# A decoder layer on one core: the opening stage rebuilt around three weight chunks and a third raw buffer

## The chip, the cores and the metric

The kernel runs on one core of one Trainium2 chip. A core has five engines, each with its own stream of instructions: TensorE (PE) for matmuls and transposes, VectorE (DVE), ScalarE (ACT), GpSimd (POOL) and SyncE (SP), which here only issues transfers. They meet through semaphores: an instruction can wait until a counter has reached a constant and can raise a counter when it is done. An engine works through its stream in order, so whatever stands behind a waiting instruction waits as well. Transfers (DMAs) are issued from SP's stream and from ACT's; those issued from one engine form one queue. The metric is the device time of one execution in microseconds (us), as the median of several runs.

## The reference, cut to what matters

`reference(x, ctx_1024, ...)` is one pre-norm decoder layer on x of shape 4 x 512 x 512, in float32. Batch by batch it computes

- a grouped attention of 32 heads on the normalised x (weights `w_qkv`, `w_out`), whose output is added to x;
- a selective state-space branch on the context (512 x 256): a projection by `in_proj_w`, a causal convolution of four taps, SiLU (`u`), a projection to 16 values `dt_lo` and to 16 rows each of B and C (`x_proj_w`), `delta = softplus(dt_proj_w dt_lo + bias)`, and the scan over time `state = state * exp(delta * A) + delta * u * B`, `y = sum over the 16 states of state * C`, plus `D * u`, gated by SiLU of the attention's normalised output;
- a second attention of 16 heads with rotary position codes (weights wq, wk, wv, wo, 512 x 2048), and a mixture of four experts of which each token takes two (`we1`, `we2`).

The weights of the second attention and of the experts are 24 arrays of 128 x 2048 floats here. These are the chunks of this document.

## The kernel before, in words

**Stages.** `run` (line 444) writes the streams of all engines for one stage, and `fresh` (line 438) puts a barrier of all engines with a clearing of the semaphores between two stages. The stages are: the opening (`alone`), a first stage (`first`) without the second attention, and four blocks (`attend`), one for each batch, in which the second attention and the experts of one batch run beside the first attention and the scan of the next. The change lies in the opening and in the first stage. A stage ends when every engine has come to the end of its stream; SP's stream ends with waits for the transfers that must have landed.

**Chunks in two halves.** Every float32 weight is used as the sum of two bfloat16 halves, so that a product is three bfloat16 matmuls (`pe3`, line 420). A chunk is loaded from HBM into a raw buffer (`raw_in`, line 1241), ACT copies it to bfloat16 (`chunk_hi`, line 1253, one instruction of 2048 columns or two of 1024), the remainder is formed (`chunk_lo`: on POOL as two subtractions of 1024 columns, line 1639; or on PE by an identity matmul less the high half, `split`, line 1020, copied out by ACT, line 1268), and both halves are written to an HBM array `pair_d` (`pair_out`, line 1245), from which the four blocks load them. The tile `pair` has four slots: slots 0 and 1 take the halves of chunk m by turns (`NPAIR`, 2), and slots 2 and 3 serve as the two raw buffers (`NRAW`, 2). `NCH_ALONE` (line 187) says how many of the 24 chunks the opening makes, 4 before; the first stage makes the other 20: five beside the projections, and one at every second step j from 0 to 28 of its attention loop (`SPLIT_AT`, line 192). Of the first stage's chunks the first ten (`SPLIT_PE`) get their low half from PE, the others from POOL one step later.

**The opening's work** is three things side by side: the front of the state-space branch for the first batch (`in_project`, `conv`, `silu`, `x_project`, `steps_in`, `dt_project`, `steps_raw`, `softplus`, `deltas`); the normalised, transposed features of x (`x_stats` to `norm_rows`, `to_features`, `features_next`); and the weights `in_w`, `w_qkv` and `w_out` in halves (`stage_hi` on ACT, `stage_lo` on DVE), beside the chunks. ACT's order is written out by hand at lines 1372 to 1413, POOL's at 1698 to 1702, DVE's at 2010 to 2027, PE's at 951 to 956, and SP's at 621 to 634 and 699 to 704. ACT begins when four transfers counted on `front_in` have landed: `in_w`, the parameters, `xpw` and the identity. On POOL `context_lo` comes first and then `chunk_lo` of each chunk as its high half is there. The softplus is an Exp and a Ln of 2048 columns, each behind a table load; the state matrix `nega` is one more Exp, placed last but for chunk 3.

**The first stage's start.** ACT issues two raw chunks and the rows B and C of state 0 (`load_b`, `load_c`, read from `xd_d`, where the opening's SP has put them), then makes the decays of scan unit 0 (`decays`, line 1296), the copy of row C (`c_copy`), and the projection's evictions (`parts`). POOL first sets constants (`ones`, line 1704: the tiles `vaug` and `kst`), then multiplies `du` by row B (`inputs`, line 1672), which DVE scans (`scan`, line 1872); POOL adds the product to `ys` (`add_product`). A stage has 32 scan units, handed from POOL to DVE and back. In the first stage ten of them run beside the five `parts`, and 22 in the attention loop, where DVE also takes a maximum of every score row (line 2174), and after each eight steps hands the maxima on (`split_maxima`, lines 2143 to 2159, then SP's `maxima`), for which PE's next score columns wait.

Of the kernel before, what the change touches and what calls it, by code (L numbers as in the profile page):

```python
# [30 lines left out]
P = 128  # L31
# [155 lines left out]
NCH_ALONE = 4  # L187
# [27 lines left out]
SEMS = """const_in x_in be2_in raw_in0 raw_in1 front_in qkv_in stage_hi stage_lo stk_out0 stk_out1 stk_out2 stk_out3 stk_out4 stk_in0 stk_in1  # L215
# [24 lines left out]
def build(nc, x, ctx_t, w_qkv, w_out, in_w, xp_w, dt_w, params, bias_rows, be2, chunks, ident, causal,  # L240
          rope, out):
    with ExitStack() as ctx:
# [199 lines left out]
        def run(b, scan_beside, nxt, front, alone=False):  # L442
# [11 lines left out]

            def raw_part(m, i, n):


                raw = raw_at(m)
# [6 lines left out]
            def pair_part(m, half, i, n):  # L465

                to = pair[:, m % NPAIR, half]
# [33 lines left out]
            if alone:  # L501
                place([("fx", k) for k in range(KC)], (0, 1))
# [40 lines left out]
            with nc.Block() as block:  # L543
# [19 lines left out]
                def _(sp):  # L563
# [154 lines left out]
                def _(pe):  # L718
# [232 lines left out]
                    if alone:  # L951
                        in_project()
                        to_features(ROWS_X)
# [108 lines left out]
                    if between:  # L1062
# [39 lines left out]
                        pe.wait_ge(s_["ones"], 2)  # L1102
# [84 lines left out]
                def _(act):  # L1187
# [33 lines left out]
                    def softplus():  # L1221
# [3 lines left out]
                        nc.scalar.activation(spa, spa, ACT.Exp, scale=-1.0).then_inc(*own.one())  # L1225
                        act.wait_ge(*own.now())
# [14 lines left out]
                    def raw_in(m):  # L1241
                        kind, i, _ = CHUNKS[mine[m]]
                        nc.scalar.dma_start(raw_at(m), chunks[CHUNK_ROW[kind] + i]).then_inc(s_[f"raw_in{m % NRAW}"], 16)

                    def pair_out(m):
# [4 lines left out]
                        nc.scalar.dma_start(pair_d[mine[m]], pair[:, m % NPAIR]).then_inc(s_[f"pair_out{m % NPAIR}"], 16)  # L1250

                    def chunk_hi(m):


                        act.wait_ge(s_[f"raw_in{m % NRAW}"], 16 * (m // NRAW + 1))
                        if m >= NPAIR:
# [4 lines left out]
                        else:  # L1261
                            nc.scalar.activation(pair[:, m % NPAIR, 0], raw_at(m), ACT.Copy).then_inc(s_["ch_hi"], 1)
                        if m:
# [41 lines left out]
                    def c_copy(step, early):  # L1305

                        for n, i in enumerate(scans[step]):
                            if i % NU == 0 and (n == 0) == early:
                                s = i // NU
                                act.wait_ge(s_[f"c_in{s % 2}"], 16 * (s // 2 + 1))  # L1310
# [61 lines left out]
                    if alone:  # L1372
                        act.wait_ge(s_["front_in"], 64)
# [6 lines left out]
                        silu(0)  # L1380
                        chunk_hi(0)
                        for e in range(2, EC):
                            pad_in(e)
                            silu(e - 1)
                        act.wait_ge(s_["qkv_in"], 16)
                        stage_hi(1)
                        silu(EC - 1)
# [3 lines left out]
                        chunk_hi(2)  # L1391
# [917 lines left out]
```

## Time and profile before

| | us |
|---|---|
| median of the three runs shown | 2644.95 (2644.4 to 2647.83) |
| the profiled execution | 2647.14 |
| its span, first to last instruction | 2645.4 |
| busy: PE, DVE, ACT, POOL | 2228.4, 1773.0, 1279.3, 1017.3 |

The profiled execution took 2647.14 us, of which the span is 2645.4 us and 1.7 us lie around it; it is 2.2 us above the median of the runs. In the rows below, a timeline line gives the start in us from the span's start, the time taken, engine and line, the operation with the tiles that it writes and reads, and in brackets the idle time ahead of it with what ended it. Lines of merged instructions (x4) give the time from the first one's start to the last one's end. ACTq and SPq are the parts of an engine that issue transfers. A transfer's time to landing is counted from its issue. The tile `region` holds most working arrays, so the line number tells what an instruction does.

### The profile page before, as it was taken

The page shows a single profiled execution, that of the slowest core. Times are in us where ns is not written, and L with a number is a line of the kernel's source. Part 1 is how long each engine was busy: PE and PEld are TensorE (multiplying, and loading weights), DVE is VectorE, ACT ScalarE, POOL GpSimd, SP SyncE. Part 2 cuts the span into 40 slices and gives each one's busy share as a digit, 9 for nine tenths or more (in the row PEclk, how much of TensorE's full clock was granted, in tenths as well). Part 3 has the DMA queues.
Part 4 walks back from the last instruction along what each step waited for, and adds up shares of the span by engine and source line. Part 5 has one row for each costly group of instructions (what it writes and reads, how often), then busy time and mean ns, then how long its engine had stood idle before and what let it go on. Part 6 is the DMA issues. An engine that isn't in the chain of part 4 may idle for free. (4 is left out here: it accounts for less than half of the span.)

```text
span 2645.4 us, 28589 instructions
## 1 busy us (share of the span) xinstructions
PE 2228.4 (84%) x9976; PEld 1003.1 (38%) x9976; DVE 1773.0 (67%) x2613; ACT 1279.3 (48%) x2222; POOL 1017.3 (38%) x468
## 2 busy tenths in 40 slices
PE   3557657799988888899988888899988888899989
PEld 1222112455543223355543223355543223455544
DVE  5668886898874654898874654898874664544431
ACT  5445554476642554466642454466642454243421
POOL 2667872386631011387641011387642011100021
PEclk7677678899988999899998999899997999899989
DMA  5575531544424102444424102444424102423211
GB/s 192 174 212 202 176 112 33 181 141 126 128 60 80 45 12 86 133 143 126 127 63 86 45 9 85 127 142 131 127 65 90 45 17 72 123 83 100 90 60 64
DMA packets 94847, 272.06 MB, mean 103 GB/s; under 512 B 15008, under 2 KB 31904, under 8 KB 75504
## 3 DMA queue, kind: packets, MB, share of 16 engines
q1 hardware_dynamic: 69360, 186.33, 25.2%
q10 hardware_dynamic: 25344, 83.90, 9.7%
q8 instruction: 81, 1.33, 0.2%
q14 instruction: 62, 0.51, 0.1%
HBM read 190.35 MB, written 41.68 MB: 88 GB/s over the span
## 5 line engine op out<-in xcount | busy, mean ns | idle before, releaser
L2174 DVE TENSOR_REDUCE nm<-PS 128x1 f32<-128x512 f32 x512 | 333.3, 682 | 205.5 <-PE PS L1069 204.1
L1680 POOL TENSOR_TENSOR region<-region 128x1024 f32<-128x1024 f32 x128 | 395.8, 3093 | 72.9 <-DVE region L1864 34.5
L1669 POOL TENSOR_TENSOR ys<-ys,region 128x1024 f32<-128x1024 f32 x128 | 323.1, 2524 | 222.0 <-DVE region L1882 222.0
L1561 ACT ACTIVATE region<-PS 128x1024 f32<-128x1024 f32 x256 | 258.1, 1022 | 234.8 <-PE PS L1080 230.3
L423 PE MATMUL PS<-ht,pair 128*128 128x512 bf16 x768 | 300.7, 392 | 68.7 <-PEq L440 27.2
L424 PE MATMUL PS<-ht,pair 128*128 128x512 bf16 x768 | 300.2, 391 | 0.0
L425 PE MATMUL PS<-ht,pair 128*128 128x512 bf16 x768 | 299.9, 390 | 0.0
L1069 PE MATMUL PS<-region 96*128 96x512 bf16 x512 | 215.5, 428 | 85.6 <-DVE nm L2174 83.4
L1878 DVE TENSOR_TENSOR_SCAN region<-region 128x1024 f32<-128x1024 f32 x96 | 278.6, 2902 | 5.8 <-POOL region L1680 5.8
L1080 PE MATMUL PS<-region 99*128 99x512 bf16 x512 | 205.2, 421 | 38.4 <-ACT region L1561 36.6
L1334 ACT ACTIVATE region<-PS 128x512 f32<-128x512 f32 (+1 forms) x192 | 101.0, 526 | 236.0 <-PE PS L831 229.1
L423 PE MATMUL PS<-pair,region 128*128 128x512 bf16 x512 | 198.2, 387 | 15.0 <-ACT region L1350 12.3
L424 PE MATMUL PS<-pair,region 128*128 128x512 bf16 x512 | 197.4, 386 | 0.0
L425 PE MATMUL PS<-pair,region 128*128 128x512 bf16 x512 | 196.6, 384 | 0.0
L858 PE MATMUL PS<-region 128*128 128x512 f32 (+3 forms) x512 | 163.4, 465 | 8.0 <-ACT region L1467 6.3
L843 PE MATMUL PS<-region 128*128 128x128 f32 (+3 forms) x512 | 170.0, 454 | 0.0
L1729 POOL TENSOR_TENSOR hid<-hid,region 128x512 f32<-128x512 f32 x16 | 20.7, 1293 | 379.6 <-DVE region L1828 269.2
L1695 POOL TENSOR_TENSOR region<-region 128x512 bf16<-128x512 f32 x64 | 72.5, 1152 | 237.4 <-ACT region L1367 237.3
L1069 PEld LDWEIGHTS PS<-region 96*128 96x128 bf16 x512 | 51.6, 101 | 285.1 <-DVE nm L2174 198.8
L1882 DVE TENSOR_TENSOR region<-region,PS 128x1024 f32<-128x1024 f32 x128 | 156.3, 1221 | 4.4
L1688 POOL TENSOR_TENSOR region<-region 128x512 bf16<-128x512 f32 x24 | 27.7, 1155 | 336.9 <-ACT region L1534 336.9
L1096 PE MATMUL PS<-region 128*32 128x512 f32 x1024 | 152.9, 673 | 1.1 <-ACT region L1561 1.1
(227 smaller groups left out, 4202.0 us busy)
## 6 DMA issues: line engine op xcount, KB each, us to landing
pair<-pair_d SPq DMA_DIRECT2D x96, 1024.0 KB, 5.1
region<-xd_d ACTq DMA_DIRECT2D x128, 256.0 KB, 3.8
region<-region SPq DMA_DIRECT2D x256, 128.0 KB, 2.8
pair<-chunks ACTq DMA_DIRECT2D x24, 1024.0 KB, 7.7
pair_d<-pair ACTq DMA_DIRECT2D x24, 1024.0 KB, 4.8
region<-stk_d SPq DMA_DIRECT2D x120, 128.0 KB, 5.7
stk_d<-region SPq DMA_DIRECT2D x20, 384.0 KB, 3.2
xt<-x SPq DMA_DIRECT2D x4, 1024.0 KB, 5.9
```

Of the source, the lines that this page charges most:

```text
L423: nc.tensor.matmul(dst, l(0), r(0), start=start, stop=False)
L424: nc.tensor.matmul(dst, l(0), r(1), start=False, stop=False)
L425: return nc.tensor.matmul(dst, l(1), r(0), start=False, stop=stop)
L843: nc.tensor.matmul(dst, qr[:, h % 2, 0, P * t:P * (t + 1)], qr[:, h % 2, 1, 0:P * (t + 1)], start=True, stop=False)
L858: last = nc.tensor.matmul(PS[:, 7, P * kt:S], vp[:, g % 2, kt, P * hh:P * (hh + 1)], pt[:, at + P * kt:at + S], start=kt == 0, stop=kt == ...
L1069: nc.tensor.matmul(dst, qstack(c)[0:KM, h, P * t:P * (t + 1)], kst[0:KM, (HPC * c + h) // R1], start=True, stop=True).then_inc(*A.one())
L1080: last = nc.tensor.matmul(dst[:, r], kst[0:KM + 3, g, P * kt:P * (kt + 1)], qstack(c)[0:KM + 3, R1 * g + 2 * r2 + r - HPC * c], start=True ...
L1561: nc.scalar.activation(pt1[:, n % 2, q - 1:q + 1], src, ACT.Exp, scale=SCALE1).then_inc(*Bf.one())
L1669: nc.gpsimd.tensor_tensor(y, y, mem.bx[:, i % 2], ALU.add).then_inc(s_["y_acc"], 1)
L1680: nc.gpsimd.tensor_tensor(mem.bx[:, i % 2], mem.du[:, NE * u:NE * (u + 1)], mem.bb[:, s % 2].unsqueeze(1).to_broadcast([P, NE, S]), ALU.mu ...
L1878: nc.vector.tensor_tensor_scan(flat, mem.da[:, i % 2].rearrange("p e n -> p (e n)"), flat, 0.0, ALU.mult, ALU.add).then_inc(*own.one())
L2174: nc.vector.tensor_reduce(nm1[:, c % 2, i:i + 1], src, AX.X, ALU.max, negate=True).then_inc(*Af.one())
```

## The change

Two parts belong together.

*In the opening.* Three chunks instead of four, all three raw loads issued at once: the third raw buffer is a new place in `region` (`raw_third`), the third pair takes slot 2 of `pair`, and therefore waits until chunk 0's low half is done. The order on each engine is new. SP counts `in_w` alone and moves x ahead of `xpw`. ACT starts on `in_w`, makes `w_qkv`'s high half and the features before the SiLUs, which it does after the four `pad_in`, and takes chunk 2's high half ahead of `steps_in`; `w_out`'s high half and two small copies also come ahead of `steps_in`, and `nega`'s Exp sits inside the softplus. The writing out of a pair (`pair_out`) is no longer tied to the next `chunk_hi`. PE's transposes of x use four banks instead of two. POOL sets the first stage's ones at the beginning, and starts on the chunks' low halves when all four convolutions are done. DVE does `w_out`'s low half ahead of the deltas.

*In the first stage.* Rows B and C of state 0 are loaded by the opening's SP, which waits for them; the ones are there. It makes 21 chunks, so that one more is made at step j = 30, with its low half on POOL at step 31.

```diff
-NCH_ALONE = 4
+NCH_ALONE = 3
...
+        raw_third, _ = carve(at_gf - 2304, [CH])
...
+                return raw_third if alone and m == NRAW else raw_at(m)
...
+                return pair[:, NPAIR if alone and m == NPAIR else m % NPAIR]
...
-                place([("fx", k) for k in range(KC)], (0, 1))
+                place([("fx", k) for k in range(KC)], (0, 1, 6, 7))
...
# SP, opening
-                        sp.dma_start(inw_st[0], inw_st[1]).then_inc(s_["front_in"], 16)
+                        sp.dma_start(inw_st[0], inw_st[1]).then_inc(s_["inw_in"], 16)
                         sp.dma_start(cxf, ctx_t[front]).then_inc(s_["ctx_in"], 16)
+                        sp.dma_start(identf[:], ident).then_inc(s_["front_in"], 16)
                         sp.dma_start(par[:], params).then_inc(s_["front_in"], 16)
+                        sp.dma_start(xt[:], x[0]).then_inc(s_["x_in"], 16)
                         sp.dma_start(xpw[:], xp_w).then_inc(s_["front_in"], 16)
-                        sp.dma_start(identf[:], ident).then_inc(s_["front_in"], 16)
-                        sp.dma_start(xt[:], x[0]).then_inc(s_["x_in"], 16)
...
+                    if alone:
+                        sp.wait_ge(s_["stage_lo"], 2)
+                        sp.dma_start(mem_first.bb[:, 0], xd_d[0:1].to_broadcast([P, S])).then_inc(s_["b_in0"], 16)
+                        sp.dma_start(mem_first.cb, xd_d[DS:DS + 1].to_broadcast([P, S])).then_inc(s_["c_in0"], 16)
+                        sp.wait_ge(s_["b_in0"], 16)
+                        sp.wait_ge(s_["c_in0"], 16)
...
# PE, opening
                         in_project()
+                        pe.wait_ge(s_["front_in"], 48)
                         to_features(ROWS_X)
...
# ACT, softplus
                         nc.scalar.activation(spa, spa, ACT.Exp, scale=-1.0).then_inc(*own.one())
+                        if alone:
+                            nc.scalar.activation(nega[:], col("a_log", 0, EC * DS), ACT.Exp).then_inc(s_["stage_hi"], 1)
...
# ACT, chunk_hi
-                        if m >= NPAIR:
+                        if alone and m == NPAIR:
+                            act.wait_ge(s_["ch_lo"], 2)
+                        elif m >= NPAIR:
...
# ACT, opening, the new order
+                        act.wait_ge(s_["inw_in"], 16)
                         stage_hi(0)
                         context()
-                        for m in range(NRAW):
+                        for m in range(NRAW + 1):
                             raw_in(m)
+                        act.wait_ge(s_["front_in"], 48)
                         pad_in(0)
                         pad_in(1)
...
                         act.wait_ge(s_["qkv_in"], 16)
                         stage_hi(1)
+                        pad_in(2)
                         features_next()
+                        pad_in(3)
+                        silu(0)
+                        silu(1)
+                        chunk_hi(0)
+                        silu(2)
+                        act.wait_ge(s_["const_in"], 64)
+                        nc.scalar.activation(identb[:], identf[:], ACT.Copy).then_inc(*own.one())
+                        nc.scalar.activation(causb[:], causf, ACT.Copy).then_inc(*own.one())
+                        silu(3)
                         chunk_hi(1)
+                        stage_hi(2)
+                        pair_out(0)
...
+                        chunk_hi(2)
                         steps_in()
                         for e in range(EC):
                             steps_raw(e)
+                        pair_out(1)
                         softplus()
+                        pair_out(2)
...
# ACT, first stage
                         for m in range(NRAW):
                             raw_in(m)
-                        load_b(0)
-                        load_c(0)
...
# POOL, opening
+                    if alone:
+                        ones()
+                        context_lo()
+                        pool.wait_ge(s_["conv_done"], EC)
+                        for m in range(NCH_ALONE):
+                            chunk_lo(m)
+                        return
...
# POOL, first stage
-                        ones()
...
# DVE, opening
                         stage_lo(1)
                         features_next()
+                        dve.wait_ge(s_["u_done"], EC)
                         through(0)
+                        stage_lo(2)
                         deltas()
-                        stage_lo(2)
```

## Rows read from the trace of the kernel before

**Rows 1.** Busy time by engine in two stretches, with PEclk, DMA share, GB/s.

```profile
0.00:78.50 78.50, 21.44 (x56) 8.34 (x56) 36.82 (x60) 39.61 (x49) 19.79 (x13) 0.68 0.49 187
168.00:400.00 232.00, 152.54 (x480) 37.41 (x480) 188.47 (x208) 120.75 (x145) 169.46 (x66) 0.74 0.47 164
```

**Rows 2.** ACT's timeline, the end of the opening and the first stage's start.

```profile
43.18 0.59 ACT L1232 ACTIVATE region<-PS 48x512 f32<-48x512 f32 x1 [3.23 <-PE PS L790]
...
53.90 1.28 ACT L1225 ACT_TABLE_LOAD   x1
...
58.42 2.00 ACT L1227 ACTIVATE region<-region,par 128x2048 f32<-128x2048 f32 x1
...
66.74 1.04 ACT L1259 ACTIVATE pair<-pair 128x1024 bf16<-128x1024 f32 x1
...
73.03 0.33 ACTq L1250 DMA_DIRECT2D pair_d<-pair  x1
...
80.66 1.33 ACT L1302 ACTIVATE hid<-region,nega 128x511 f32<-128x511 f32 x2 [11.93 <-issue]
...
89.19 0.67 ACT L1493 ACTIVATE region<-PS,par 128x512 f32<-128x512 f32 x1
```

**Rows 3.** POOL's timeline: chunk halves, ones and scan inputs, 68 to 260.

```profile
68.81 4.20 POOL L1642 TENSOR_TENSOR pair<-pair 128x1024 bf16<-128x1024 f32 x2 [16.93 <-ACT pair L1260]
78.57 0.52 POOL L1706 MEMSET region<- 128x512 f32 x1 [5.57 <-POOLq L440]
...
87.83 4.64 POOL L1680 TENSOR_TENSOR region<-region 128x1024 f32<-128x1024 f32 x2 [5.17 <-DMA region<-xd_d]
...
253.80 6.20 POOL L1642 TENSOR_TENSOR pair<-pair 128x1024 bf16<-128x1024 f32 x2
```

**Rows 4.** DMA issues, 66 to 78.5: count, KB, us to landing.

```profile
pair_d<-pair ACTq DMA_DIRECT2D x1, 1024.0 KB, 3.9
```

**Rows 5.** DVE's timeline, the opening.

```profile
16.01 0.54 DVE L1848 TENSOR_SCALAR region<-region,par 128x512 f32<-128x512 f32 x1
...
18.82 0.54 DVE L1848 TENSOR_SCALAR region<-region,par 128x512 f32<-128x512 f32 x1
...
31.44 3.36 DVE L2010 TENSOR_TENSOR wqkv<-region,wqkv 128x3072 bf16<-128x3072 f32 x1 [0.53 <-ACT wqkv L1370]
...
60.45 2.50 DVE L1860 TENSOR_TENSOR region<-region 128x512 f32<-128x512 f32 x4 [20.02 <-ACT region L1227]
62.87 2.49 DVE L1864 TENSOR_TENSOR region<-region 128x512 f32<-128x512 f32 x4
```

**Rows 6.** PE's timeline, the opening's last matmuls and the first stage's projection.

```profile
37.35 5.79 PE L790 MATMUL PS<-region,xpw 128*48 128x512 f32 x8
43.87 1.95 PE L798 MATMUL PS<-region 16*128 16x512 f32 x4 [0.73 <-ACT region L1232]
48.81 3.77 PE L798 MATMUL PS<-region 16*128 16x512 f32 x4 [2.99 <-ACT region L1219]
...
83.19 0.22 PE L423 MATMUL PS<-wqkv,ht 128*128 128x128 bf16 x1
```

**Rows 7.** DMA issues of the opening and the first stage's start, 0 to 130.

```profile
region<-w_out SPq DMA_DIRECT2D x1, 1024.0 KB, 17.4
```

**Rows 8.** DVE's timeline, the first stage's first scan, and inside its attention loop.

```profile
90.63 2.40 DVE L2073 TENSOR_TENSOR region<-region 128x512 f32<-128x512 f32 x1 [11.49 <-ACT region L1496]
92.95 2.28 DVE L1878 TENSOR_TENSOR_SCAN region<-hid,region 128x1024 f32<-128x1024 f32 x1
...
96.40 0.69 DVE L2078 TENSOR_TENSOR region<-region 128x512 bf16<-128x512 f32 x1
...
255.28 2.80 DVE L1878 TENSOR_TENSOR_SCAN region<-hid,region 128x1024 f32<-128x1024 f32 x1
...
330.37 2.33 DVE L2156 TENSOR_TENSOR region<-region 32x128 f32<-32x128 f32 x1
...
391.49 0.28 DVE L2156 TENSOR_TENSOR region<-region 32x128 f32<-32x128 f32 x1
```

More of the change, by code:

```diff
@@ L453, in run, with row_loads, raw_slot, raw_sem @@
             dl_out, du_out = (mem_first.dl, mem_first.du) if alone else (mem_later.dl, mem_later.du)
+            def row_loads(s):
+                return s // 2 + 1 - (first and s % 2 == 0)
+            def raw_slot(m):
+                return raw_third if alone and m == NRAW else raw_at(m)
+            def raw_sem(m):
+                return s_["raw_in2"] if alone and m == NRAW else s_[f"raw_in{m % NRAW}"]
+            def pair_slot(m):
+                return pair[:, NPAIR if alone and m == NPAIR else m % NPAIR]
             def raw_part(m, i, n):
-                raw = raw_at(m)
+                raw = raw_slot(m)
                 if CHUNKS[mine[m]][0] != "qk":
@@ L465, in pair_part @@
             def pair_part(m, half, i, n):
-                to = pair[:, m % NPAIR, half]
+                to = pair_slot(m)[:, half]
                 if CHUNKS[mine[m]][0] != "qk":
@@ L1101, in _ @@
                         pe.wait_ge(s_["a_free"], a_pos["v1", 0] + 1)
-                        pe.wait_ge(s_["ones"], 2)
+                        if attend:
+                            pe.wait_ge(s_["ones"], 2)
                         for j in range(JCOLS + NCOLS + 1):
@@ L1242, in raw_in @@
                         kind, i, _ = CHUNKS[mine[m]]
-                        nc.scalar.dma_start(raw_at(m), chunks[CHUNK_ROW[kind] + i]).then_inc(s_[f"raw_in{m % NRAW}"], 16)
+                        nc.scalar.dma_start(raw_slot(m), chunks[CHUNK_ROW[kind] + i]).then_inc(raw_sem(m), 16)
                     def pair_out(m):
@@ L1261, in chunk_hi @@
                         else:
-                            nc.scalar.activation(pair[:, m % NPAIR, 0], raw_at(m), ACT.Copy).then_inc(s_["ch_hi"], 1)
-                        if m:
+                            nc.scalar.activation(pair_slot(m)[:, 0], raw_slot(m), ACT.Copy).then_inc(s_["ch_hi"], 1)
+                        if m and not alone:
                             pair_out(m - 1)
@@ L1309, in c_copy @@
                                 s = i // NU
-                                act.wait_ge(s_[f"c_in{s % 2}"], 16 * (s // 2 + 1))
+                                if s or not first:
+                                    act.wait_ge(s_[f"c_in{s % 2}"], 16 * row_loads(s))
                                 if i:
@@ new lines, in _ @@
+                        chunk_hi(0)
[4 more added lines that the diff above has]
+                        silu(3)
+                        chunk_hi(1)
+                        stage_hi(2)
+                        pair_out(0)
+                        for m in range(NRAW + 1, NCH_ALONE):
+                            act.wait_ge(s_["ch_lo"], 2 * (m - NRAW + 1))
+                            raw_in(m)
@@ L1399, in _ @@
+                        for m in range(3, NCH_ALONE):
+                            chunk_hi(m)
                         nc.scalar.activation(ropet[:, 0], ropet[:, 0], ACT.Copy, scale=SCALE2 ** 0.5).then_inc(*own.one())
@@ L1408, in _ @@
                                                      ACT.Copy).then_inc(*own.one())
-                        nc.scalar.activation(nega[:], col("a_log", 0, EC * DS), ACT.Exp).then_inc(s_["stage_hi"], 1)
                         for m in range(3, NCH_ALONE):
-                            chunk_hi(m)
-                        pair_out(NCH_ALONE - 1)
+                            pair_out(m)
                         return
@@ L1676, in inputs @@
                                 add_product(i - 2)
-                            pool.wait_ge(s_[f"b_in{s % 2}"], 16 * (s // 2 + 1))
+                            if s or not first:
+                                pool.wait_ge(s_[f"b_in{s % 2}"], 16 * row_loads(s))
                             if i >= 2:
@@ L1696, in expert_lo @@
                                                     ALU.subtract).then_inc(s_["hm_lo"], 1)
-                    if alone:
-                        context_lo()
-                        for m in range(NCH_ALONE):
-                            chunk_lo(m)
-                        return
                     def ones():
```

18 lines of the change are left out of this document (3 added, 15 removed).

## The prediction

> **What bounds the kernel now.** I first read busy time by engine over stretches, to see what kind of stage the change touches. In the 78.5 us of the opening no engine is busy for more than about half: ACT 39.6, DVE 36.8, PE 21.4 and POOL 19.8 us [rows 1]. A stage like that is bound by a chain of waits, so I next read the engines' timelines backwards from its end. The first stage's first instruction is POOL's memset at 78.57 [rows 3]. Before it, ACT issues the writing out of chunk 3's pair at 73.03 [rows 2], which lands 3.9 us later [rows 4], at 76.93; so the last landing to the next stage is 1.64 us of barrier. The write waited for POOL's two halves (68.81, 4.20 us) [rows 3], these for ACT's halves of chunk 3 at 66.74 [rows 2], and those only for their turn in ACT's stream: they stand behind the softplus and some small copies. So chunk 3, which needs nothing from the branch beside it, sets the end. The branch itself is done earlier: DVE's deltas begin at 60.45 and end at 65.36 [rows 5].
>
> Last I read the first stage's start. POOL has its inputs only at 87.83, having waited 5.17 us for the row transfers; ACT's first eviction is at 89.19, and DVE's first scan at 92.95, 14.4 us after the barrier [rows 2, 3, 8]. From there the scan units pass between POOL and DVE in a steady rhythm.
>
> **The opening, step by step.** With chunk 3 gone, I look for what is late next. DVE's order up to the convolutions is unchanged: the first begins at 16.01 and one takes 2.81 us (16.01 to 18.82) when nothing disturbs it [rows 5]. The moves ahead of it (ACT starts on `in_w` alone, x ahead of `xpw`) can shift x's arrival by a few tenths, which I cost at nothing. Since POOL now holds back, all four run undisturbed: 16.0 + 4 x 2.81 = 27.25 us. ACT's last SiLU and so `u` come at about 28, PE's `x_project` (5.79 us) [rows 6] at about 34. Ahead of that SiLU ACT waits for the constants. In the kernel before, `w_out`, the last of them, lands 17.4 us after an issue at about 5.9 [rows 7], at 23.3; one more megabyte delays it by at most the 3.9 us of [rows 4], to 27.2, which is in time.
>
> Then two engines want the same thing. At 27.25 DVE goes on with `w_qkv`'s low half (3.36 us) [rows 5], and POOL starts chunk 0's low half (4.20 us alone) [rows 3]. The trace shows that such pairs take turns, instruction by instruction: POOL's halves at 253.80 take 6.20 us, while DVE's scan at 255.28 takes 2.80 us where 2.28 is usual [rows 3, 8]. The scan begins to run when POOL's first half ends, and POOL's second half when the scan ends. So I add them: 27.25 + 3.36 + 4.20 = 34.8 us, whichever comes first. ACT, which by then has done chunk 1's high half and `w_out`'s, stops at `pair_out(0)` for exactly this. Then comes chunk 2's high half, two instructions as at 66.74, 2.0 us [rows 2]: 36.8. It stands ahead of `steps_in` (0.59) [rows 2], which is at 37.4, although `x_project` was there at 34.
>
> *A rule beside this.* The Trainium skill's page "SBUF — State Buffer", section "Who interferes with whom", states that VectorE and GpSimd share a port pair which one instruction holds to its end, and that a tensor_tensor with both inputs in SBUF contends with GpSimd's reads. It speaks against starting POOL where DVE has such work. By POOL's row alone the chain would stand at 34.6 instead of 37.4; by the rule, as by the rows, at 37.4.
>
> The branch goes on as before. Two `dt_project` matmuls take 1.95 us at PE's higher clock and 3.77 at the lower [rows 6]; PE idles some 3 us before them as it did before 48.81, so I take the slow value for the first bank. From `steps_in`'s end to the last of the eight evictions that makes about 6.9 us (5.8 if PE is fast, 7.4 if it stays slow): 44.3. The softplus took from 53.90 to 60.42 [rows 2], 6.5 us; `nega`'s Exp adds 0.25, its own table load is gone: 51.05. The deltas are 2.50 + 2.49 with a small overlap, 4.9, and `nega`'s negation 0.2 [rows 5]: 56.15. With 1.64 us of barrier the first stage starts at 57.8 instead of 78.57: **20.8 us less**.
>
> What is costed at nothing there is hidden by the softplus. DVE's `w_out` half moves from behind the deltas to ahead of them; POOL's remaining four halves and DVE's other work take turns until about 45 to 48, before the deltas' start at 51. If that cover went, each further turn would cost 2.1 us. The last `pair_out` is issued at about 48 and lands by 53. SP waits for `xd`, `stage_lo(1)` and the row loads of state 0; these are issued at about 40 and land within 6. POOL's ones (0.5 us and a longer memset) lie where it waited for the context. The third raw load delays only transfers used later.
>
> **The first stage's start.** The raw loads, the decays and the copy of row C no longer wait for rows. PE's first bank is ready 83.19 - 78.57 = 4.6 us after the barrier [rows 6]. ACT's decays (1.33 us) [rows 2] now need an Exp table load (1.28 us) ahead of them, since the opening's last function is a Ln; with the copy this still ends near 4. From the eviction at 89.19 to the scan at 92.95 are 3.76 us, of which DVE's subtraction at 90.63 lost 2.40 - 0.69 = 1.7 to POOL [rows 2, 8]; POOL has finished its inputs (4.64 us) [rows 3] by then. So the first scan is at 4.7 + 2.05 = 6.75 us after the barrier instead of 14.4: **7.6 us less**. Row loads of state 1 and the chunks then follow the same rhythm, so I carry this through.
>
> **The added chunk.** Through step 29 the chunks fall as before. At j = 30 ACT gets 1.9 us of copy, most of which lies in its waits, and at 31 POOL 4.20 us, 6.20 with turns. Close by, DVE hands over the last score maxima. In such a handover an instruction of 0.28 us took 2.33 beside POOL's halves (330.37 against 391.49; two more lost as much or less) [rows 8], and PE waits for it. No row has the chunk at that place: free is one end, 8 us (POOL 6.2 and ACT 1.9, all on the path) the other. I take two lost turns, 2 x 2.05 = **4.1 us**, as it is nearest to that handover.
>
> **Sum.** 20.8 + 7.6 - 4.1 = 24.3 us off the profiled execution's 2647.1 would give 2622.8; it lies 2.2 us above the median. Off the median, 2644.95, it gives 2620.7; I say 2621.
>
> **The rivals.** *No turns where I count them*: POOL and DVE do not collide in the opening and the added chunk is free. Then `steps_in` is bound by PE at about 35 and the start by 55.4; 2644.95 - 23.2 - 7.6 = 2614. For it: the two may fall on either side of each other. Against it: the slow halves at 253.80 [rows 3].
>
> *The early start is given back*: the 7.6 us vanish in the attention loop, because its turns fall otherwise or a transfer holds a step. 2621 + 7.6 = 2628. For it: in 168 to 400 POOL is busy 169 and DVE 188 of 232 us [rows 1], so turns are frequent. Against it: nothing in the loop is timed from outside the stage.
>
> *Nothing of the opening is gained*: the waits for the row loads or `pair_out` reach as far as chunk 3 did. 2644.95 - 7.6 + 4.1 = 2641.5. Against it: each of those has 3 us or more of slack.
>
> *Slower*: PE's clock in the attention loop falls. From 168 to 400 PE is busy 152.5 us at a granted clock of 0.74 of full speed [rows 1], a mixture of its two levels, 1.2 and 2.4 GHz; PE there works in short groups between waits, and the groups shift. At a mean of 0.60 the same work takes 152.5 x (0.74/0.60 - 1) = 36 us more: 2657, if all of it is on the path. It decides below 0.74 x 152.5 / (152.5 + 24.3) = 0.64. Against it: the loop's groups stay the same.
>
> The Trainium skill's page "TensorE: Matmul & The Clock Gate", section "A second HAM failure mode: psum-queue depth-cycling", tells of that: PE idling briefly between groups of matmuls swings between the levels. The row's 0.74 agrees that it does so here.
>
> **How the numbers follow.** My forecast has 0.61, no turns 0.17, given back 0.16 (together faster, 0.94), nothing gained 0.02, slower 0.04. The range takes in the first three with their bounds: below, 2614 less 4 for an earlier start (evictions at 5.8, x early); above, 2628 with the chunk's dear end, 4 more: 2610 to 2632. A difference of 0.2%, 5.3 us, is about what a measurement of this kernel can tell from none. Faster 0.94, same 0.02, slower 0.04.
>
> **What would show it.** The barrier's end at about 58, with DVE's deltas last before it; POOL's first chunk half and `w_qkv`'s low half one behind the other near 27 to 35; ACT waiting there for POOL; the first scan 6 to 7 us after the barrier; an added POOL pair next to the last handover. I would be wrong if the deltas wait on DVE itself, if the first stage after its start is not as long as before but for some 4 us, or if the four blocks' length changes.

## The result, and the profile after

The changed kernel takes 2617.26 us (median of four runs, 2617.1 to 2617.61) against 2644.68 us for the kernel before (four runs beside them): a ratio of 0.9896, 95% interval 0.9884 to 0.9908, so 24 to 31 us less. The forecast was 2621. The profiled execution took 2617.11 us, with a span of 2614.8. I read its opening from the end again, first ACT's timeline. These lines answer to [rows 2].

```profile
16.37 2.77 ACT L1400 ACTIVATE wqkv<-region 128x3072 bf16<-128x3072 f32 x1 [1.32 <-DMA region<-w_qkv]
...
35.46 0.34 ACTq L1277 DMA_DIRECT2D pair_d<-pair  x1
35.90 1.06 ACT L1288 ACTIVATE pair<-region 128x1024 bf16<-128x1024 f32 x1 [3.36 <-POOL pair L1678]
...
37.80 0.57 ACT L1259 ACTIVATE region<-PS 48x512 f32<-48x512 f32 x1
40.52 0.69 ACT L1243 ACTIVATE region<-PS,par 128x512 f32<-128x512 f32 x1 [2.14 <-PE PS L821]
...
46.94 1.28 ACT L1250 ACT_TABLE_LOAD   x1
...
51.60 2.00 ACT L1254 ACTIVATE region<-region,par 128x2048 f32<-128x2048 f32 x1
...
60.14 0.83 ACTq L1270 DMA_DIRECT2D pair<-chunks  x2
61.00 1.28 ACT L1331 ACT_TABLE_LOAD   x1 [4.76 <-PEq L441]
...
65.49 0.69 ACT L1529 ACTIVATE region<-PS,par 128x512 f32<-128x512 f32 x1 [1.38 <-PE PS L426]
```

The reader is to see four things: ACT held for 3.36 us by POOL's first chunk, with `steps_in` behind it at 37.80; the first eviction waiting 2.14 us for PE; the softplus beginning at 46.94; and the first stage's first instruction at 60.14, where it was 78.57. DVE's timeline of the changed kernel [rows 5, 8]:

```profile
16.73 0.54 DVE L1885 TENSOR_SCALAR region<-region,par 128x512 f32<-128x512 f32 x1
...
28.00 3.35 DVE L2047 TENSOR_TENSOR wqkv<-region,wqkv 128x3072 bf16<-128x3072 f32 x1
...
33.67 8.84 DVE L1906 TENSOR_SCALAR ys<-region,par 128x512 f32<-128x512 f32 x4
42.43 4.21 DVE L2047 TENSOR_TENSOR wout<-region,wout 128x2048 bf16<-128x2048 f32 x1
...
53.63 2.50 DVE L1897 TENSOR_TENSOR region<-region 128x512 f32<-128x512 f32 x4 [7.00 <-ACT region L1254]
56.05 2.49 DVE L1901 TENSOR_TENSOR region<-region 128x512 f32<-128x512 f32 x4
58.46 0.18 DVE L2065 TENSOR_SCALAR nega<-nega 128x64 f32<-128x64 f32 x1
...
67.56 2.28 DVE L1915 TENSOR_TENSOR_SCAN region<-hid,region 128x1024 f32<-128x1024 f32 x1
```

The deltas are last before the barrier, as predicted, and they wait for the softplus and not for DVE itself: 7.00 us of idle time lie ahead of them. The first scan is 67.56 - 60.14 = 7.42 us after the barrier, where it was 14.38. POOL's timeline of the changed kernel [rows 3], the last line from the attention loop:

```profile
28.17 11.79 POOL L1678 TENSOR_TENSOR pair<-pair 128x1024 bf16<-128x1024 f32 x4 [19.11 <-DVE region L1890]
39.92 4.56 POOL L1678 TENSOR_TENSOR pair<-region,pair 128x1024 bf16<-128x1024 f32 x2
60.16 4.65 POOL L1717 TENSOR_TENSOR region<-region 128x1024 f32<-128x1024 f32 x2 [15.67 <-POOLq L441]
...
358.51 4.20 POOL L1678 TENSOR_TENSOR pair<-pair 128x1024 bf16<-128x1024 f32 x2
```

Four halves in 11.79 us, where two alone took 4.20 [rows 3]: the 3.4 us beyond 8.40 are nearly all DVE's `w_qkv` half. The added chunk in the loop, at 358.51, took POOL 4.20 us, as if alone; but a DVE instruction of the last handover waited for it. DVE's timeline of the changed kernel there [rows 8]:

```profile
360.74 2.11 DVE L2194 TENSOR_TENSOR region<-region 32x128 f32<-32x128 f32 x1
362.88 2.28 DVE L2197 CAST region<-region 32x128 bf16<-32x128 f32 x1
```

The first of them is the one that took 0.28 us at 391.49 before; the second had lost its turn before too, as the same timeline of the kernel before shows:

```profile
391.80 2.25 DVE L2159 CAST region<-region 32x128 bf16<-32x128 f32 x1
```

PE's timeline of the changed kernel [rows 6]:

```profile
28.98 4.95 PE L813 MATMUL PS<-region,xpw 128*48 128x512 f32 x8 [10.06 <-ACT region L1238]
38.48 7.14 PE L821 MATMUL PS<-region 16*128 16x512 f32 x8 [4.55 <-ACT region L1259]
```

All eight lines of `dt_project` (each of its four matmuls leaves two in the profile), 7.14 us, ran at or near the lower clock's pace (3.77 for four in [rows 6]), behind 4.55 us in which PE had nothing to do. The windows view of the changed kernel has TensorE's granted clock, as a share of full speed, third from the end; 0.50 is the lower level, 1.2 GHz:

```profile
34.00:40.00 6.00, 1.52 (x2) 0.79 (x3) 6.00 (x3) 2.48 (x3) 6.00 (x4) 0.88 0.47 186
40.00:48.00 8.00, 5.62 (x7) 1.33 (x5) 6.63 (x3) 6.12 (x9) 4.49 (x2) 0.50 0.50 147
```

**Where the time went.** Each profile divides into the opening, the way to the first scan, the 16 units from there to the 17th scan, the rest of the first stage, and the four blocks behind it. The starts are those of the scans and of each stage's first transfers; the two last columns come from later runs of the same two kernels (below).

| us | before | changed | before again (e11) | changed again (e7) |
|---|---|---|---|---|
| opening | 78.57 | 60.14 | 78.48 | 59.82 |
| barrier to first scan | 14.38 | 7.42 | 14.50 | 6.85 |
| first to 17th scan | 149.91 | 145.00 | 147.44 | 147.32 |
| 17th scan to the stage's end | 243.53 | 244.08 | 243.33 | 244.05 |
| the rest of the span | 2159.01 | 2158.16 | 2158.95 | 2158.16 |
| span | 2645.4 | 2614.8 | 2642.7 | 2616.2 |

The first pair of columns differs by 30.6 us, the second by 26.5. The odd line is the third: 4.9 us less in one pair and 0.1 in the other.

### The profile page after: what moved, and what is told of

The parts are those of the page before. It is cut to its first block and busy times, and to the rows that moved or that the text cites. A ratio compares the mean times of both kernels' runs of the same rounds, so it can differ in the third digit from the quotient of the medians.

```text
span 2614.8 us, 28422 instructions
## 1 busy us (share of the span) xinstructions
PE 2201.6 (84%) x9807; PEld 999.9 (38%) x9976; DVE 1778.2 (68%) x2613; ACT 1279.2 (49%) x2222; POOL 1025.2 (39%) x468
## 5 line engine op out<-in xcount | busy, mean ns | idle before, releaser
L425 PE MATMUL PS<-ht,pair 128*128 128x512 bf16 x755 | 294.8, 390 | 33.9 <-PEq L441 22.9
L424 PE MATMUL PS<-ht,pair 128*128 128x512 bf16 x728 | 284.2, 390 | 40.6 <-ACT region L1380 23.5
L426 PE MATMUL PS<-ht,pair 128*128 128x512 bf16 x751 | 292.5, 389 | 0.7
L425 PE MATMUL PS<-pair,region 128*128 128x512 bf16 x505 | 195.4, 387 | 3.5 <-issue 0.7
L426 PE MATMUL PS<-pair,region 128*128 128x512 bf16 x507 | 195.2, 385 | 0.4
L424 PE MATMUL PS<-pair,region 128*128 128x512 bf16 x461 | 178.9, 388 | 15.6 <-ACT region L1380 12.4
```

What stands on the lines that cost most here:

```text
L424: nc.tensor.matmul(dst, l(0), r(0), start=start, stop=False)
L425: nc.tensor.matmul(dst, l(0), r(1), start=False, stop=False)
L426: return nc.tensor.matmul(dst, l(1), r(0), start=False, stop=stop)
```

## The experiments

My theory: the opening's end moved by 18.4 us because chunk 3 is gone from it and the branch's chain is shorter; the first scan's 7 us are the early rows and ones; both reach the end of the stage. The rivals: one of the two is given back, or the order of chunk kinds in the loop brought the unexpected 5 us. Each diff is against the changed kernel unless it says otherwise.

**e1_four_chunks: the fourth chunk back in the opening.**

```diff
-NCH_ALONE = 3
+NCH_ALONE = 4
```

> The changed kernel with four chunks in the opening again, all else as changed. Theory A (chunk 3 ends the opening; the loop's extra gain of 5 us is a matter of when things fall, not of which chunk falls where): chunk 3's high half comes after the softplus near 54, its low half near 56 to 61 in turns with the deltas, its write lands near 65, so the first stage starts at about 66 instead of 60.1, and is some 1.7 us shorter than the 396.5 us it takes now: about 2621.5 us. Rival K (the extra 5 us come from the other kinds of chunks that PE splits in the loop): the first stage is 5 us longer as well, about 400 us, and the time about 2626.

Measured: 2629.59 us, ratio 0.9945 (0.9930 to 0.9960), above both expected times; the first stage began at 70.46 and was 396.64 us long, where the changed kernel has 396.50. From the 17th scan to the end it took 243.36 us, as in the kernel before, and from the first to the 17th scan 146.88 us. With e2 below, which has the other chunks in the old order and 147.05 us there, this speaks against the chunk kinds: the 5 us did not come from which chunks the loop makes. The start was 4.5 us later than expected. ACT's timeline of this kernel shows why:

```profile
39.67 0.33 ACTq L1270 DMA_DIRECT2D pair<-chunks  x1
40.10 1.06 ACT L1288 ACTIVATE pair<-region 128x1024 bf16<-128x1024 f32 x1 [7.88 <-POOL pair L1678]
```

The fourth raw load waits in ACT's stream for POOL's second chunk, 7.88 us, and `steps_in` behind it comes at 42.01. So this run adds a wait as well as a chunk, and its 12.3 us are no clean price of the chunk.

**e2_before_three: three chunks in the kernel before, nothing else.**

```diff
-NCH_ALONE = 4
+NCH_ALONE = 3
```

> The kernel before with three chunks in the opening, nothing else changed. Theory A: with chunk 3 gone the old order ends with the write of chunk 2, landing near 70, so the first stage starts at about 71.5 instead of 78.6, and is 1.7 us longer than its 407.8 us: about 2639.5 us. Rival K: the first stage is about 5 us shorter by the shifted kinds, about 404.5 us, and the time about 2634.5. If the opening's end does not move, chunk 3 was not what ended it.

Measured: 2636.01 us, ratio 0.9967 (0.9954 to 0.9980), the first stage from 70.12. Chunk 3 was last, and without it the old order can start 8.5 us earlier; the other 10 of the 18.4 us are the new order's. The time fell between the two expected, 2639.5 and 2634.5. Both had been reckoned from the first profile of the kernel before, with its 149.91 us to the 17th scan, where this run has 147.05.

**e3_rows_late: rows B and C of state 0 loaded in the first stage again.** The ones stay in the opening.

```diff
-                return s // 2 + 1 - (first and s % 2 == 0)
+                return s // 2 + 1
...
                         for m in range(NRAW):
                             raw_in(m)
+                        load_b(0)
+                        load_c(0)
...
```

> The changed kernel, but rows B and C of state 0 are loaded in the first stage again, as before; the ones stay in the opening. Theory A: the first scan is again about 14 us after the barrier instead of 7.4, the opening is as now, and the first stage is 7 us longer, about 403.5 us: 2624 us. Rival G (the early start is given back in the loop): the first stage keeps about 396.5 us, 2617. If the loop's extra 5 us hang on when it starts, up to 408 us and 2629.

Measured: 2625.97 us, ratio 0.9930 (0.9911 to 0.9946), with the barrier at 60.30 as in the changed kernel. POOL's timeline of this kernel:

```profile
70.09 4.65 POOL L1711 TENSOR_TENSOR region<-region 128x1024 f32<-128x1024 f32 x2 [25.49 <-DMA region<-xd_d]
```

POOL has its inputs 9.8 us after the barrier, where the changed kernel has them at once; the first scan is 14.91 us after it, and the kernel ends 8.7 us later than the changed one (8.1 later than in e7), for 7.5 us at the scan; 7 had been expected. The early start is not given back; the rival falls.

**e4_steps_first: `steps_in` ahead of the wait for POOL.**

```diff
                         stage_hi(2)
+                        steps_in()
                         pair_out(0)
...
                         chunk_hi(2)
-                        steps_in()
```

> The changed kernel with steps_in ahead of pair_out(0) and chunk 2's high half on ACT. Theory A (POOL's turns with DVE hold ACT, and with it steps_in): steps_in goes from 37.8 to about 34.3, right behind x_project, the dt_project matmuls run beside chunk 2's high half and at the higher clock, the evictions end near 42 to 43 instead of 46.9, and the first stage starts near 56: 4 us less, about 2613 us. Rival: the opening is bound by POOL's chunks or the writes behind them, and the start stays within 1 us of 60.1: 2617.

Measured: 2614.75 us, ratio 0.9887 (0.9873 to 0.9902); `steps_in` at 34.02 and the first stage from 56.12 instead of 60.14. PE's timeline of this kernel:

```profile
34.71 1.95 PE L821 MATMUL PS<-region 16*128 16x512 f32 x4 [0.73 <-ACT region L1259]
38.36 3.23 PE L821 MATMUL PS<-region 16*128 16x512 f32 x4 [1.70 <-ACT region L1244]
```

The windows view of this kernel has TensorE's granted clock beside the first four:

```profile
34.50:38.30 3.80, 1.95 (x4) 0.66 (x4) 3.80 (x3) 3.26 (x6) 3.80 (x3) 1.00 0.77 287
```

With 0.73 us of idle time ahead of them instead of 4.55, the first four lines take 1.95 us at a clock of 1.00, where the changed kernel had 0.50. ACT's hold was therefore on the path, and it costs twice: by the wait, and by the clock that PE has after it. Of the 4.0 us at the barrier 2.5 are seen at the end (3.1 against e7); from the first to the 17th scan this profile has 147.16 us.

**e5_qkv_lo_later: DVE's `w_qkv` half behind the features and the products, so that POOL goes first.**

```diff
-                        stage_lo(1)
                         features_next()
                         dve.wait_ge(s_["u_done"], EC)
                         through(0)
+                        stage_lo(1)
                         stage_lo(2)
```

> The changed kernel, ACT's order untouched, but on DVE w_qkv's low half goes behind the features and the D u products, so that it no longer meets POOL's first chunk half. Theory A (the turns with DVE put chunk 0's low half at 35.4, and ACT's stop for it holds steps_in): POOL's two halves of chunk 0 end near 32.5, steps_in comes at about 35 instead of 37.8, and the first stage starts near 57 instead of 60.1: about 2614 us. Rival (no turns: POOL is simply slow there, or ACT is held by something else): steps_in and the start stay within 0.5 us, 2617.

Measured: 2614.89 us, ratio 0.9886 (0.9871 to 0.9900), but four runs from 2610.69 to 2619.2, and the profile is of the longest. ACT's timeline in it has the `w_qkv` load late:

```profile
20.80 2.76 ACT L1400 ACTIVATE wqkv<-region 128x3072 bf16<-128x3072 f32 x1 [5.86 <-DMA region<-w_qkv]
```

That is 20.80 us instead of 16.37, with the same issues in the same order, and all that follows is late. The profile says nothing on the question.

**e6_before_shifted: the kernel before, with a second write of `xd_d` at the end of the opening.** It computes the same and only shifts the first stage.

```diff
                         sp.wait_ge(s_[f"pair_out{k}"], 16 * len(mine[k::NPAIR]))
+                    if alone:
+                        sp.dma_start(xd_d, xd[DR:DR + 2 * DS]).then_inc(s_["xd_out"], 16)
+                        sp.wait_ge(s_["xd_out"], 32)
```

> The kernel before, with one more small write at the opening's end (the same 64 KB once more, for which SP waits), which shifts the first stage by about 2.2 us and changes nothing in it. Theory P (the 64.5 us from the 11th to the 17th scan of the kernel before, 60.5 to 61.5 in all the others, are a matter of how PE's clock happens to fall there): the stage's length moves, to 404 to 407 us, and that stretch to some 61 us; the whole takes 2645 to 2648. Rival F (the stretch is fixed by the order of instructions): 407.8 us and 64.5 us again, 2648.

Measured: 2644.3 us, just below the 2645 to 2648 expected, ratio 0.9999 (0.9990 to 1.0009), the first stage from 80.27 and 405.16 us long; from the first to the 17th scan 147.33 us, where the first profile of before has 149.91, and from the 11th 61.57, where it has 64.47. So the order of instructions does not fix the longer figures; whether the shift or the single execution makes the difference is for e11.

**e7_changed_again: the changed kernel unaltered.**

> The changed kernel once more, unaltered, to be measured beside the next one: 2617 us, a first stage of 396.5 us.

Measured: 2617.86 us, ratio 0.9897 (0.9882 to 0.9912); its profile is the last column of the table: 147.32 instead of 145.00 us to the 17th scan, and a first stage of 398.22 us instead of the 396.5 expected.

**e8_halves: e4, with the softplus's Ln and the deltas in two halves, and `nega`'s negation ahead of the deltas.**

```diff
+                            for e in range(0, EC, 2):
+                                nc.scalar.activation(spa[:, e:e + 2], spa[:, e:e + 2], ACT.Ln,
+                                                     bias=col("one", 0)).then_inc(s_["sp_log"], 1)
+                            return
...
+                            for h in range(0, EC, 2):
+                                dve.wait_ge(s_["sp_log"], h // 2 + 1)
...
-                        deltas()
                         dve.wait_ge(s_["stage_hi"], len(stages) + 1)
                         nc.vector.tensor_scalar(nega[:], nega[:], -1.0, None, ALU.mult).then_inc(*own.one())
+                        deltas()
```

> The version with steps_in first (expected and found to start the first stage near 56), and the softplus's Ln in two halves, so that the deltas of the first two tiles run beside the second half, with nega's negation ahead of them. Theory: the chain after the evictions is softplus, deltas, negation, barrier; 2.5 us of deltas less about 1 for the added instruction and 0.2 of negation leave the start at 54 to 54.7, 2 us earlier, and the time 4 to 6 us below the changed kernel: 2611 to 2613. Rival: the last write of a pair (issued near 46, landing near 50 to 51) or SP's rows end the opening then, and it stays near 56: 2614.5.

Measured: 2614.11 us, ratio 0.9882 (0.9867 to 0.9897), 3.75 us below e7_changed_again, which ran beside it; 2611 to 2613 was expected. The first stage began at 55.60, only 0.5 us ahead of e4's; the evictions ended 0.4 us later than there. DVE's timeline of this kernel has the deltas:

```profile
49.19 1.29 DVE L1904 TENSOR_TENSOR region<-region 128x512 f32<-128x512 f32 x2 [2.27 <-ACT region L1256]
50.40 1.28 DVE L1908 TENSOR_TENSOR region<-region 128x512 f32<-128x512 f32 x2
51.60 1.28 DVE L1904 TENSOR_TENSOR region<-region 128x512 f32<-128x512 f32 x2
52.81 1.28 DVE L1908 TENSOR_TENSOR region<-region 128x512 f32<-128x512 f32 x2
```

They run back to back for the same 4.9 us, and begin 1.18 us after the Ln's start (48.01) instead of 2.03 in e4. The halves can therefore gain only the half Ln, 0.85 us, and not the 1.5 us that I had reckoned.

**e9_halves_qkv_later: e8 with e5's move.**

> The kernel of e8_halves with VectorE's low half of w_qkv moved behind the features and the four D*u products, as in e5_qkv_lo_later. Theory H: what that move saved in e5_qkv_lo_later (2614.89 against 2617.26 us) was the 3.36 us in which ScalarE was held ahead of pair_out(0) with the evictions queued behind it; in e8_halves the evictions no longer stand behind that, so the move is worth nothing here: steps_in at 34.3 us, the barrier passed at 55.6 us (54.6 to 56.6), 2614.1 us (2612.5 to 2616). Rival: the fewer turns between VectorE and GpSimd are worth something by themselves (GpSimd's four first halves took 11.79 us in the changed kernel and 8.93 us in e5_qkv_lo_later): the barrier 2 to 3 us earlier, about 2611.5 us.

Measured: 2612.62 us (2611.49 to 2613.59), ratio 0.9880 (0.9864 to 0.9897), the lowest median of the study; the first stage from 54.48, with `steps_in` at 34.05. That is 1.1 us ahead of e8: just outside what theory H allowed (54.6 to 56.6), and about half of the 2 to 3 us of the rival. So neither held as stated. The intervals of the two ratios overlap almost wholly, and how much of e5's gain is the hold on ACT, which e8 no longer has, is not settled.

**e10_qkv_lo_later_again: e5 unaltered.**

> The kernel of e5_qkv_lo_later unaltered, for another profile: in that one the w_qkv load ended the wait of ScalarE at 20.80 us, against 16.37 us in the changed kernel, and everything after it was later. Theory H: with that load as early as in the changed kernel, GpSimd's first halves start at 28 us and ScalarE isn't held ahead of pair_out(0), so steps_in stands at 34.3 to 35 us instead of 37.8, the barrier is passed at 56 to 57 us, and the time is 2614 us (2612 to 2616). Rival: the load is late again because of the order itself; then the wait at 20.8 us comes back and the time is 2615 to 2619 us.

Measured: 2615.1 us (2610.75 to 2615.42), ratio 0.9887 (0.9873 to 0.9902); this time the profile is of the shortest run, with the `w_qkv` load in at 15.25. ACT's timeline of this kernel:

```profile
31.75 0.33 ACTq L1277 DMA_DIRECT2D pair_d<-pair  x1
32.18 1.06 ACT L1288 ACTIVATE pair<-region 128x1024 bf16<-128x1024 f32 x1 [0.30 <-issue]
...
34.13 0.59 ACT L1259 ACTIVATE region<-PS 48x512 f32<-48x512 f32 x1
```

No wait for POOL is left, and `steps_in` comes at the end of PE's product, 34.10. The first stage begins at 54.08, 2 us earlier than expected: from the end of `steps_in` (34.72) to the softplus's load (40.87) are 6.15 us, where the changed kernel has 8.57, and PE's two groups of four took 1.95 and 2.27 us here. The other three runs took 2615.08 to 2615.42, so this profile shows the turn gone, but not what the median execution does.

**e11_before_again: the kernel before unaltered.**

> The kernel before unaltered, for a second profile of it: how much of the 407.82 us of its first stage, and of the 64.47 us from its 11th to its 17th scan, belongs to that one execution. Theory P (chance of the clock's falls): the stretch from the 11th to the 17th scan comes out anywhere from 61 to 65 us and the first stage from 405 to 408 us. Rival: the order of the instructions before sets it; then 64.5 us and 407.8 us again, within 0.3 us.

Measured: one run of 2644.48 us, the third column of the table: 147.44 us from the first to the 17th scan, first stage 405.27 us. As e11 has no shift, the difference lies in the single execution. I read TensorE's clock in 77 us from the first score matmuls of the attention loop on (in the last two of the three windows these reach some 3 to 5 us beyond the 17th scan). The windows view of the kernel before (us; then for PE, its weight loads, DVE, ACT and POOL the busy time with its count; then PE's clock, DMA share and GB/s):

```profile
166.39:243.39 77.00, 53.44 (x120) 18.81 (x122) 53.27 (x64) 37.29 (x51) 40.10 (x17) 0.76 0.59 199
```

The same view of the kernel before again, and then of the changed kernel:

```profile
166.79:243.79 77.00, 52.40 (x125) 18.05 (x124) 55.85 (x64) 38.98 (x53) 42.42 (x18) 0.78 0.60 200
```

```profile
140.06:217.06 77.00, 52.22 (x125) 18.16 (x124) 55.85 (x65) 40.23 (x55) 47.04 (x18) 0.78 0.65 207
```

The same program had a granted clock of 0.76 there once and 0.78 once. Over all thirteen profiles the stretch from the first to the 17th scan took 149.9 us once (before), 145.0 and 145.2 in two (the changed kernel and e10), and 146.7 to 147.6 in the other ten, of both orders. That one kernel's executions differ there by 2.3 to 2.5 us, as much as half of the unexpected 5, is shown for both kernels.

The traces also show where. Up to the 10th scan all thirteen profiles agree, with 67.29 to 67.33 us from the first. The windows view from the 10th to the 11th scan, of the changed kernel and of the changed kernel again:

```profile
134.89:152.06 17.17, 13.45 (x30) 5.05 (x29) 8.25 (x9) 8.73 (x13) 10.46 (x5) 0.82 1.06 276
```

```profile
133.97:152.37 18.40, 14.79 (x30) 5.32 (x29) 8.26 (x9) 8.73 (x13) 11.62 (x6) 0.77 1.04 279
```

PE does the same 30 lines in 13.45 us at a clock of 0.82 and in 14.79 at 0.77, and the 11th scan comes 1.2 us earlier. So much earlier, it begins ahead of POOL's next multiplication, as DVE's timeline of the changed kernel and of the changed kernel again shows:

```profile
152.06 3.05 DVE L1915 TENSOR_TENSOR_SCAN region<-hid,region 128x1024 f32<-128x1024 f32 x1
```

```profile
152.37 4.25 DVE L1915 TENSOR_TENSOR_SCAN region<-hid,region 128x1024 f32<-128x1024 f32 x1
```

POOL's `inputs` begins 18.2 us after the 10th scan in both, which is 1.05 us behind the 11th in the first and 0.25 us ahead of it in the second; so the turn changes hands and another 1.2 us go. e10, the other with 145 us, has 0.82 and a scan of 2.76 us. The first profile of before lost its 2.5 us behind that place: 1.6 us from the 11th to the 12th scan, at a clock of 0.70 where the same kernel again had 0.78, and 1.2 us behind the 12th, where the clocks are nearly alike (0.75 and 0.74). Most of the difference thus goes with the granted clock and with who has the turn first; why the clock differs between executions of one kernel, and what made the last 1.2 us, stays open.

## Why the prediction was near, and where its steps missed

**The mechanism held.** Chunk 3 was what ended the opening (e2), the deltas are what ends it now, and the first scan is early because its inputs are there at the barrier (e3). By the second pair of columns the terms are 18.66 + 7.65 + 0.12 - 0.72 + 0.79 = 26.50 us, against the 20.8 + 7.6 - 4.1 = 24.3 predicted; two spans of one kernel differ by 1.4 us (changed) and 2.7 us (before). But two terms missed, by 2.1 and by 3.4 us, in opposite directions: that the sum came within 4 us of the measured time is in part luck. One of the signs that I had named also showed: behind its first scan the first stage was to be some 4 us longer, and it was 4.4 us shorter in the first pair of profiles and 0.6 longer in the second.

**The convolutions' end** was put at 27.25 and was 28.00. x's arrival, for which I had allowed "a few tenths" and costed nothing, moved by 0.72: the first convolution began at 16.73 instead of 16.01 [rows 5]. Which of the reordered transfers did that was not tried.

**The turns of DVE and POOL** came as predicted: 28.00 + 3.35 + 4.20 = 35.55, and the writing out of chunk 0 is issued at 35.46. `steps_in` ended at 38.37, for 37.4: 0.7 us late by the convolutions, 0.3 by the issue ahead of chunk 2's half. The Trainium skill's page "SBUF — State Buffer", section "Who interferes with whom", states besides that a tensor_scalar whose operands allow it can enter a mode with two ports and then contends as well. The trace agrees: the four products of D and `u` took 8.84 us beside POOL's halves where the profile before has 1.67. I had included that loss in "take turns until about 45 to 48"; the two engines were through at 44.5 and 46.6, with the softplus as cover to 53.6.

**The evictions** are the mis-sized step of the opening: "5.8 if PE is fast, 7.4 if it stays slow", I took 6.9, and it was 46.94 - 38.37 = 8.6 us. My upper bound was no bound: by its own row, twice 3.77 us for the matmuls and 1.3 for the last two evictions make 8.8. Here nearly all eight lines ran at the lower clock, with 0.50 from 40 to 48 us, behind 4.55 us of idle time that the wait for POOL and chunk 2's half make. In e4 that idle time is 0.73 us, and from the end of `steps_in` (34.61) to the softplus's load (42.91) are 8.3 us, of which 2.0 are chunk 2's half, now inside. The rest came nearly as predicted: 6.7 us from the softplus's table load to the deltas' start, and 1.5 instead of 1.64 from the last instruction to the next stage. So the start was at 60.14 instead of 57.8.

**The first stage's start**: 7.42 us (6.85 in the second profile) instead of 6.75, 7.0 to 7.7 us gained instead of 7.6. The first bank's evictions came at 65.49, 5.35 us after the barrier, not 4.7; PE had not finished.

**The added chunk** is the other mis-sized term: 4.1 us predicted, of a range from 0 to 8. From the 17th scan to the stage's end the four profiles with the chunk outside the loop (before, before again, e1, e6) have 243.33 to 243.53 us, the nine with it 243.85 to 244.27: 0.3 to 0.9 us. Of the two lost turns that I had charged, one came: the handover's instruction beside the added pair took 2.11 us instead of 0.28, 1.8 us more. It took 2.11 or 2.12 in all nine and 0.28 in the four. The time between the last two handovers grew by it, from some 59.0 to 60.7 us in most of them, but 0.8 of that came back behind the handover. What was mis-sized is the number of turns, and what I had left out is the slack behind them. The row that gave the price was also misread: at 330.37 DVE lost its turn not to a chunk's half but to `add_product`, as POOL's timeline of the kernel before shows:

```profile
330.22 2.34 POOL L1669 TENSOR_TENSOR ys<-ys,region 128x1024 f32<-128x1024 f32 x1
```

The price of a turn, 2.05 us, was near the 1.8 measured all the same.

**The four blocks** were 0.8 us shorter in both pairs, which I had costed at nothing; the cause was not looked for.

**The rivals.** "No turns where I count them" fails in the opening, where the turn came as counted; in the loop one of two came, at less than its price. "The early start is given back" and "nothing of the opening is gained" fall by e3 and the profile after. PE's clock in the loop did not fall: the windows view of the changed kernel, over the loop, has 0.75, where [rows 1] has 0.74:

```profile
141.70:368.00 226.30, 146.05 (x468) 35.95 (x469) 185.58 (x206) 121.31 (x143) 175.36 (x67) 0.75 0.53 178
```

## What to carry to other kernels

When an engine's stream holds work of two chains, look at what stands behind each wait: one wait for POOL that belonged to a chunk held the branch here, and moving one call ahead of it brought the barrier 4.0 us forward (e4) and the end 2.5 to 3. Price a piece of work added to a loop by the instructions that will stand beside it at that very step, and by the slack behind them: the turn lost here was 1.8 us, and 0.3 to 0.9 us of it were left at the stage's end. And take a second profile of the unaltered kernel before explaining a difference of a few us inside a long stage.

## What was not expected of the hardware

The stretch from the first to the 17th scan took 145.0 and 147.3 us in two executions of the changed kernel, and 149.9 and 147.4 in two of the kernel before; of the 4.9 us between the first two profiles there, 4.8 were gone in the second pair. A load of 1.5 MB, issued at 4.02 us as the same entry of the same queue, let ACT go on at 15.25 in one execution of a kernel and at 20.80 in another (e10 and e5). And two short matmuls, four lines of the profile, took from 1.95 us at a granted clock of 1.00, with 0.73 us of idle time ahead, to about 3.6 (half of 7.14) at 0.50 after 4.55 us of idle time, so the idle time ahead of a short group went with its price.
